# A 2-block transformer kernel on 8 cores: one more order of the same operations on every engine

### What does this kernel compute?

```python
x = x + L0_conv(_gn(x))                 # GroupNorm, 16 heads over the 49 tokens of an image, bias rpb
t = _to_tokens(x)
t = t + L1_attn(_ln_t(t))               # one causal head of 256 features over 49 tokens
t = t + L1_ffn(_ln_t(t))                # 4 experts, the best 2 of a token weighted

def L0_conv(x):
    q, k, v = split(x @ qkv_w.T + qkv_b)
    a = softmax(q * scale @ k.T + bias)
    return (a @ v) @ proj_w.T + proj_b

def L1_ffn(xf):
    w, idx = softmax(top2(xf @ gate_W + gate_b))
    expert = LN(relu(LN(xf @ W1[e] + b1[e]) * g1 + be1) @ W2[e] + b2[e]) * g2 + be2
    return sum(w * expert[idx]) + xf
```

### What does the change do?

Only the list is changed: the same entries stand in it, in another order, so the arithmetic, the tiles and the buffers stay. At the start the first pair's statistics go through before the second part's sums on VectorE, `masks` and `tail_masks` stand ahead of both, the fill of `v_pairs` and the low half of the projection weights (`proj_lo`) stand ahead of the first scores, and the loads of `xb` and of the second attention's weights are issued earlier. The centring of the second expert weights, `w2_center` and `w2_off`, moves from blocks 1 to 3 of the attention into the first expert block. At the end the 32-token tail (block 4) moves: its first product `h1:4:0` and its gate go behind products of block 3, and so do `gate_weights:4:0` and `turn_g:4:0`. In between, products of like tile shape (scores, v, attend) stand together in some places, and apart in others.

```diff
-load_xf:0:0 load_xf:0:1 load_w:0:0 load_w:0:1 load_w:0:7 zero_ffn:0:0 gn_square:0:0 gn_sums:0:0 load_w:0:2 masks:0:0
-zero_prob:0:0 group_mean:0:0 gn_stat:0:0 gn_square:0:1 gn_sums:0:1 zero_e2:0:0 gn_moments:0:0 gn_stat:0:1
-gn_moments:0:1 gn_rstd:0:0 gn_center:0:0 q_bias:0:0 gn_rstd:0:1 gn_scale:0:0 k_bias:0:0 qkv:0:0 gn_center:0:1 qkv:0:1
-v_bias:0:0 q_out:0:0 load_xf:1:0 qkv:0:2 load_xt:0:0 load_w:0:3 gn_scale:0:1 qkv:0:3 k_out:0:0 qkv:0:4 load_w:0:4
-q_out:0:1 proj_hi:0:0 k_out:0:1 qkv:0:5 q_out:0:2 qkv:0:6 q_out:0:3 gn_sums:1:0 gn_square:1:0 qkv:0:7 k_out:0:2
-v_bias_out:0:0 tail_masks:0:0 scores:0:0 proj_bias:0:0 k_out:0:3 residual_bias:0:0 v:0:0 add_rpb:0:0 row_max:0:0
-scores:0:1 shift:0:0 add_rpb:0:1 zero_v:0:0 exp:0:0 row_max:0:1 scores:0:2 y_product:0:0 sum_probs:0:0 shift:0:1
...
-scale_probs:1:0 u_out:0:0 b1_shift:0:0 w2_center:0:0 scores:1:3 u_out:0:1 exp:1:1 w2_center:0:1 score1:0:0
...
-z_rstd:3:0 gather:2:5 gate_copy:4:0 combine:3:0 h1:4:0 z_sq:3:1 store_out:2:0 h_out:3:4 z_rstd:3:1 gather:3:0
-turn_h:3:5 h1_sq:4:0 turn_h:3:6 h_out:3:5 combine:3:1 turn_h:3:7 z:3:2 h_out:3:6 gather:3:1 h_out:3:7 gate_weights:4:0
-gate_exp:4:0 z:3:3 h1_rstd:4:0 h1_scale:4:0 z_sq:3:2 be2_sum:3:1 z_rstd:3:2 z:3:4 z_sq:3:3 acc_start:3:1 combine:3:2
-z_rstd:3:3 gather:3:2 z:3:5 z_sq:3:4 combine:3:3 z_rstd:3:4 turn_g:4:0 gather:3:3 turn_h:4:0 turn_h:4:1 z_sq:3:5 z:4:0
-combine:3:4 h_out:4:0 z_rstd:3:5 gather:3:4 h_out:4:1 combine:3:5 g_out:4:0 gather:3:5 store_out:3:0 fold:4:0 z_sq:4:0
-z_rstd:4:0 base:4:0 combine:4:0 finish:4:0 store_out:4:0
+load_xf:0:0 load_xf:0:1 load_w:0:0 masks:0:0 load_w:0:1 tail_masks:0:0 group_mean:0:0 zero_ffn:0:0 gn_square:0:0
+load_xt:0:0 gn_sums:0:0 load_w:0:7 gn_stat:0:0 zero_e2:0:0 load_w:0:2 gn_moments:0:0 gn_square:0:1 gn_sums:0:1
+gn_rstd:0:0 load_w:0:3 zero_prob:0:0 gn_center:0:0 gn_stat:0:1 gn_scale:0:0 gn_moments:0:1 gn_rstd:0:1 q_bias:0:0
+v_bias:0:0 qkv:0:0 k_bias:0:0 gn_center:0:1 qkv:0:1 q_out:0:0 load_xf:1:0 load_w:0:4 qkv:0:2 zero_v:0:0 q_out:0:1
+gn_scale:0:1 qkv:0:3 k_out:0:0 qkv:0:4 proj_hi:0:0 qkv:0:5 k_out:0:1 qkv:0:6 gn_sums:1:0 gn_square:1:0 load_w:0:5
+q_out:0:2 v_bias_out:0:0 q_out:0:3 k_out:0:2 qkv:0:7 proj_bias:0:0 proj_lo:0:0 residual_bias:0:0 load_w:0:6 scores:0:0
+k_out:0:3 y_product:0:0 add_rpb:0:0 row_max:0:0 gn_stat:1:0 scores:0:1 gn_moments:1:0 shift:0:0 v:0:0 add_rpb:0:1
...
+h1:0:3 w2_center:0:0 ln1_norm:2:3 h1_rstd:0:1 h1_sq:0:2 t2:1:1 w2_off:0:0 gate:0:0 w2_center:0:1 h1_sq:0:3
...
+h_out:3:7 z:3:3 z_sq:3:2 gather:3:1 be2_sum:3:1 z_rstd:3:2 h1:4:0 acc_start:3:1 z_sq:3:3 base:4:0 combine:3:2
+z_rstd:3:3 z:3:4 h1_sq:4:0 gather:3:2 combine:3:3 z:3:5 h1_rstd:4:0 gather:3:3 h1_scale:4:0 z_sq:3:4 gate:4:0 z_sq:3:5
+turn_h:4:0 z_rstd:3:4 turn_h:4:1 gate_copy:4:0 z:4:0 gate_exp:4:0 combine:3:4 h_out:4:0 z_rstd:3:5 gather:3:4
+combine:3:5 h_out:4:1 gate_weights:4:0 gather:3:5 z_sq:4:0 z_rstd:4:0 store_out:3:0 turn_g:4:0 g_out:4:0 combine:4:0
+fold:4:0 finish:4:0 store_out:4:0
```

More of the change, by code:

```diff
@@ L141 @@
[L141 to L150, removed]
@@ L156 @@
[L156 to L165, removed]
@@ L166 @@
[L166 to L189, removed]
-attend:3:0 scale_probs:3:2 h_out:0:4 attend:3:1 out_hi:3:0 v1:2:1 out_hi:3:1 out_lo:3:0 ln2_norm:1:0 out_lo:3:1
@@ L191 @@
-scale_probs:3:3 mask1:2:0 turn_probs:3:4 be2_sum:0:0 v1_out:2:1 turn_probs:3:5 shift1:2:0 probs_out:3:4 acc_start:0:0
-turn_probs:3:6 probs_out:3:5 base:1:0 turn_probs:3:7 probs_out:3:6 turn_h:0:5 turn_h:0:6 probs_out:3:7 turn_xf:1:0
-h_out:0:5 turn_h:0:7 turn_xf:1:1 h_out:0:6 project:3:0 exp1:2:0 project:3:1 xf_hi:1:0 xf_hi:1:1 xf_lo:1:0 z:0:0
-residual:3:0 residual:3:1 ln1_rstd:3:0 z:0:1 z_sq:0:0 xf_lo:1:1 h_out:0:7 z_rstd:0:0 combine:0:0 attend:3:2 z_sq:0:1
-attend:3:3 turn_p1:2:0 ln1_shift:3:0 out_hi:3:2 z_rstd:0:1 z:0:2 out_hi:3:3 out_lo:3:2 ln1_norm:3:0 out_lo:3:3
@@ L201 @@
-xn1_lo:3:1 gather:0:3 xn1_out:3:3 xn1_lo:3:2 h1_sq:1:1 xn1_lo:3:3 load_t2:2:0 combine:0:4 u:3:0 h1_rstd:1:1 z_sq:0:5
-gather:0:4 h1:1:2 h1_scale:1:1 u_out:3:0 z_rstd:0:5 u:3:1 combine:0:5 h1:1:3 gather:0:5 u_out:3:1 ln2_stats:2:0
-h1_sq:1:2 h1:1:4 store_out:0:0 h1_sq:1:3 h1_rstd:1:2 ln2_rstd:2:0 score1:3:0 h1_sq:1:4 h1_rstd:1:3 h1_scale:1:2
-gate:1:0 mask1:3:0 h1_scale:1:3 ln2_shift:2:0 v1:3:0 shift1:3:0 ln2_norm:2:0 h1_rstd:1:4 h1:1:5 exp1:3:0 base:2:0
-h1_scale:1:4 sum1:3:0 turn_p1:3:0 gate_copy:1:0 h1_sq:1:5 v1:3:1 gate_weights:1:0 v1_out:3:0 h1_rstd:1:5 p1_out:3:0
@@ L211 @@
-z_sq:1:2 ln2_rstd:3:0 h1_scale:2:1 z_rstd:1:1 ln2_shift:3:0 ln2_norm:3:0 z_rstd:1:2 h1:2:2 combine:1:1 gather:1:1
-h1:2:3 combine:1:2 h1_sq:2:2 gather:1:2 z_sq:1:3 h1:2:4 h1_sq:2:3 z_rstd:1:3 gate:2:0 h1_rstd:2:2 combine:1:3
-h1_sq:2:4 h1_rstd:2:3 h1_scale:2:2 turn_xf:3:0 gate_copy:2:0 h1_rstd:2:4 h1:2:5 h1_scale:2:3 gather:1:3 h1_scale:2:4
-turn_xf:3:1 turn_h:2:0 xf_hi:3:0 turn_h:2:1 xf_hi:3:1 xf_lo:3:0 z:1:4 h1_sq:2:5 xf_lo:3:1 gate_weights:2:0
-gate_exp:2:0 h1_rstd:2:5 gate:3:0 h1_scale:2:5 z_sq:1:4 turn_h:2:2 gate_copy:3:0 z:1:5 h_out:2:0 z_rstd:1:4 h_out:2:1
@@ L221 @@
-h1:3:4 combine:2:1 z_rstd:2:2 z:2:3 ln2_stats:4:0 gather:2:1 h1_sq:3:4 combine:2:2 h_out:3:0 ln2_rstd:4:0 h_out:3:1
-be2_sum:2:1 turn_h:3:2 h1_rstd:3:4 z_sq:2:3 acc_start:2:1 turn_h:3:3 ln2_shift:4:0 h1:3:5 h1_scale:3:4 z_rstd:2:3
-h_out:3:2 gather:2:2 z:2:4 h_out:3:3 combine:2:3 ln2_norm:4:0 gather:2:3 h1_sq:3:5 turn_g:3:0 turn_xf:4:0 z_sq:2:4
-turn_xf:4:1 z:2:5 h1_rstd:3:5 xf_hi:4:0 z_rstd:2:4 h1_scale:3:5 combine:2:4 xf_hi:4:1 z:3:0 g_out:3:0 gather:2:4
-z_sq:2:5 xf_lo:4:0 xf_lo:4:1 z_rstd:2:5 be2_sum:3:0 gate:4:0 z_sq:3:0 acc_start:3:0 turn_h:3:4 z:3:1 combine:2:5
@@ new lines @@
+gn_scale:0:1 qkv:0:3 k_out:0:0 qkv:0:4 proj_hi:0:0 qkv:0:5 k_out:0:1 qkv:0:6 gn_sums:1:0 gn_square:1:0 load_w:0:5
+q_out:0:2 v_bias_out:0:0 q_out:0:3 k_out:0:2 qkv:0:7 proj_bias:0:0 proj_lo:0:0 residual_bias:0:0 load_w:0:6 scores:0:0
+k_out:0:3 y_product:0:0 add_rpb:0:0 row_max:0:0 gn_stat:1:0 scores:0:1 gn_moments:1:0 shift:0:0 v:0:0 add_rpb:0:1
+exp:0:0 row_max:0:1 be2_hi:0:0 scores:0:2 sum_probs:0:0 v_place:0:0 shift:0:1 v:0:1 add_rpb:0:2 y_hi:0:0
+scale_probs:0:0 exp:0:1 row_max:0:2 scores:0:3 v_place:0:1 sum_probs:0:1 shift:0:2 turn_probs:0:0 turn_probs:0:1
@@ new lines @@
+add_rpb:0:3 probs_out:0:0 scale_probs:0:1 exp:0:2 y_lo:0:0 row_max:0:3 probs_out:0:1 gn_center:1:0 shift:0:3
+turn_probs:0:2 sum_probs:0:2 probs_out:0:2 turn_probs:0:3 load_xf:2:0 attend:0:0 probs_out:0:3 gn_rstd:1:0
+w1_center:0:0 exp:0:3 attend:0:1 m_product:0:0 out_hi:0:0 out_hi:0:1 out_lo:0:0 sum_probs:0:3 project:0:0
+scale_probs:0:2 m_hi:0:0 out_lo:0:1 gn_scale:1:0 project:0:1 residual:0:0 qkv:1:0 scale_probs:0:3 m_lo:0:0
+turn_probs:0:4 q_out:1:0 residual:0:1 turn_probs:0:5 ln1_rstd:0:0 probs_out:0:4 turn_probs:0:6 gn_square:2:0
@@ new lines @@
+turn_probs:0:7 b2_center:0:0 ln1_rstd:0:1 qkv:1:1 probs_out:0:5 w1_off:0:0 probs_out:0:6 probs_out:0:7 ln1_shift:0:0
+gn_sums:2:0 attend:0:2 q_out:1:1 attend:0:3 out_hi:0:2 qkv:1:2 out_hi:0:3 ln1_norm:0:0 ln1_shift:0:1 out_lo:0:2
+ln1_norm:0:1 out_lo:0:3 project:0:2 w1_center:0:1 k_out:1:0 qkv:1:3 residual:0:2 w1_off:0:1 project:0:3 gn_stat:2:0
+k_out:1:1 b2_off:0:0 v:1:0 ln1_rstd:0:2 residual:0:3 v:1:1 v_place:1:0 gn_moments:2:0 ln1_rstd:0:3 gn_center:2:0
+gn_rstd:2:0 turn_xn1:0:0 v_place:1:1 scores:1:0 b1_center:0:0 load_xf:3:0 load_xt:1:0 turn_xn1:0:1 w1_sums:0:0
@@ new lines @@
+ln1_shift:0:2 ln1_shift:0:3 ln1_norm:0:2 add_rpb:1:0 ln1_norm:0:3 b1_off:0:0 gn_scale:2:0 b2_hi:0:0 turn_xn1:0:2
+turn_xn1:0:3 scores:1:1 row_max:1:0 xn1_out:0:0 xn1_out:0:1 qkv:2:0 add_rpb:1:1 shift:1:0 xn1_out:0:2 xn1_out:0:3
+xn1_lo:0:0 scores:1:2 gn_square:3:0 xn1_lo:0:1 xn1_lo:0:2 row_max:1:1 exp:1:0 qkv:2:1 xn1_lo:0:3 shift:1:1
+b1_shift:0:0 u:0:0 add_rpb:1:2 u:0:1 exp:1:1 row_max:1:2 u_out:0:0 sum_probs:1:0 scores:1:3 u_out:0:1 shift:1:2
+score1:0:0 q_out:2:0 sum_probs:1:1 q_out:2:1 scale_probs:1:0 v1:0:0 b2_lo:0:0 scale_probs:1:1 mask1:0:0 turn_probs:1:0
@@ new lines @@
+v1_out:0:0 turn_probs:1:1 probs_out:1:0 v1:0:1 add_rpb:1:3 probs_out:1:1 shift1:0:0 exp:1:2 row_max:1:3 turn_probs:1:2
+exp1:0:0 turn_probs:1:3 be2_lo:0:0 v1_out:0:1 shift:1:3 sum_probs:1:2 turn_p1:0:0 probs_out:1:2 qkv:2:2 p1_out:0:0
+probs_out:1:3 gn_sums:3:0 residual_bias:1:0 exp:1:3 attend:1:0 attend1:0:0 out_hi:1:0 k_out:2:0 attend:1:1 sum1:0:0
+qkv:2:3 out_lo:1:0 scale_probs:1:2 sum_probs:1:3 project:1:0 out_hi:1:1 t2:0:0 k_out:2:1 attend1:0:1 scale_probs:1:3
+out_lo:1:1 residual:1:0 turn_probs:1:4 project:1:1 turn_probs:1:5 t2:0:1 probs_out:1:4 ln1_rstd:1:0 turn_probs:1:6
@@ new lines @@
+probs_out:1:5 gn_stat:3:0 residual:1:1 store_t2:0:0 turn_probs:1:7 probs_out:1:6 attend:1:2 probs_out:1:7 scores:2:0
+ln1_shift:1:0 gn_moments:3:0 ln1_rstd:1:1 ln1_norm:1:0 attend:1:3 ln1_shift:1:1 add_rpb:2:0 w1_sums:0:1 gn_rstd:3:0
+ln1_norm:1:1 out_hi:1:2 out_hi:1:3 row_max:2:0 load_t2:0:0 scores:2:1 gn_center:3:0 gate_sums:0:0 b1_shift:0:1
+shift:2:0 v:2:0 gate_shift:0:0 gate_bias:0:0 gate_hi:0:0 gate_lo:0:0 out_lo:1:2 exp:2:0 out_lo:1:3 v:2:1 add_rpb:2:1
```

(21 more changed lines are left out.)

64 lines of the change are left out of this document (42 added, 22 removed).

### What did one profiled run look like?

One profiled execution on the slowest core, in us unless ns is written; L12 is line 12 of the kernel. 1 busy time (PEld: TensorE's weight loads), 2 busy tenths in 40 slices (PEclk: granted clock), 3 DMA queues, 4 the chain that ended last, 5 costly groups with the idle time before them and its releaser, 6 DMA issues. The chain is left out here.

```text
span 271.5 us, 6799 instructions; the slowest of 8 cores (270.4 to 271.5 us)
## 1 busy us (share of the span) xinstructions
PE 245.7 (90%) x2278; PEld 202.5 (75%) x2278; DVE 191.6 (71%) x511; ACT 203.6 (75%) x538; POOL 189.6 (70%) x200
## 2 busy tenths in 40 slices
...
GB/s 134 142 259 248 1 129 191 2 120 0 2 31 92 1 62 0 2 4 0 127 53 2 2 1 4 117 61 0 59 63 1 0 2 58 21 2 25 34 2 63
...
## 3 DMA queue, kind: packets, MB, share of 16 engines
...
...
## 5 line engine op out<-in xcount | busy, mean ns | idle before, releaser
L1081 PE MATMUL ring_ps<-w,h 128*128 128x256 f32 x192 | 45.3, 379 | 0.0
L2044 POOL TENSOR_TENSOR acc<-acc,tmp 128x256 f32<-128x256 f32 x48 | 35.1, 732 | 7.5 <-issue 1.8
L1081 PEld LDWEIGHTS ring_ps<-w,h 128*128 128x128 f32 x192 | 36.4, 190 | 5.1
L1977 POOL TENSOR_TENSOR logit<-logit,lmax 128x784 f32<-128x784 f32 x16 | 25.4, 1587 | 10.0 <-DVE lmax L1633 10.0
L1984 POOL TENSOR_TENSOR prob<-prob,rden 128x784 f32<-128x784 f32 x16 | 27.8, 1742 | 6.4 <-DVE rden L1642 6.4
L1889 POOL TENSOR_TENSOR z_r<-z_ss,minus_half 128x2 f32<-128x2 f32 (+1 forms) x25 | 17.4, 697 | 19.4 <-ACT z_sq_out L1397 19.3
L1397 ACT ACTIVATE z_sq_out<-ring_ps,root_eps 128x256 bf16<-128x256 f32 x48 | 22.3, 472 | 10.9 <-PE ring_ps L1081 10.0
L844 PE MATMUL ring_ps<-xn,wqkv 128*128 128x392 f32 (+2 forms) x80 | 26.8, 484 | 1.9 <-DVE xn L1612 1.9
L1855 DVE TENSOR_TENSOR z_s<-z_r,g_w 128x2 f32<-128x2 f32 x24 | 7.9, 327 | 28.1 <-POOL z_r L1889 22.6
L1340 ACT ACTIVATE h_sq_out<-ring_ps,root_eps 128x256 bf16<-128x256 f32 x48 | 22.7, 487 | 4.2 <-PE ring_ps L773 3.3
L1889 POOL TENSOR_TENSOR h_r<-h_ss,minus_half 128x2 f32<-128x2 f32 (+1 forms) x25 | 17.4, 699 | 8.9 <-ACT h_sq_out L1340 8.9
...
## 6 DMA issues: line engine op xcount, KB each, us to landing
...
```

The source lines that it names most:

```text
L1081: mm = pe.matmul(to[:, e * C:(e + 1) * C], h[:, row, tok], w2[:, row, :], start=False, stop=(e == 1 and c == CC - 1))
L1977: pool.tensor_tensor(logit[:, p % 2, :, :], logit[:, p % 2, :, :], lmax[:, p % 2, :].unsqueeze(2).to_broadcast([P, HEADS, N]), ALU.subtrac ...
L2044: pool.tensor_tensor(mine, mine, tmp[:, n % SLOTS, :], ALU.add).then_inc(combined.sem, 1)
```

### How fast was the old version?

| | us |
|---|---|
| time, median of 2 runs | 273.51 (273.49 to 273.52) |
| the profiled execution, its own time | 273.69 |
| its span, first to last instruction, slowest core | 271.5 |
| TensorE busy (PE) | 245.7, 90% |
| ScalarE busy (ACT) | 203.6, 75% |
| VectorE busy (DVE) | 191.6, 71% |
| GpSimd busy (POOL) | 189.6, 70% |

### What did the forecast say?

TensorE was taken to bound most of the kernel, leaving gains only where it idles. 1.5 + 2 + 0.5 - 0.7 - 0.5 = 2.8 us won, from 273.5 to 270.7 us, range 267.3 to 273.3.

### Faster or slower?

The kernel now needs 4.0% more time.

The kernel became slower: 285.07 us (median of 11 runs, 283.94 to 286.67) beside 273.84 us of the kernel before (10 runs), a ratio of 1.0402 with a 95% interval of 1.0377 to 1.0426. That is 11.2 us. The cores of the changed kernel end further apart than those before, at spans of 277.2 to 283.2 us, and the slowest of them sets the time.

The account below looks back on a forecast made before the run.

Parts of the forecast that it names:

- The idle time from 21 to 41 us: First block's softmax: half of TensorE's 3.95 us idle goes as the v_pairs fill and proj_lo leave, 2 us won.
- The start: First block's statistics: first moments go ahead of the second part's sums, q's first product starts near 8.8, about 1.5 us won.
- The centring of w2: Crowded attention blocks: moving the second expert weights' centring out of them may return 0.5 us.
- The middle: Middle of the kernel: slightly more changes between scores, v, attend and full-size products, charged at 0.5 us lost.
- The end: Tail's gate weights follow block 3's last combine, so the last link starts about 0.7 us later.
- The other side: Gate chain exposed, 3.4 us; later-load and mid-kernel VectorE waits eat the start's gains: about 277 us; over 2% slower: 0.04.

### Why was the prediction wrong?

The prediction was 270.7 us, 2.8 us won; the kernel took 285.07 us beside 273.84, so it lost 11.2.

**The main cause is the new order of the first image block.** With the first 173 entries of the list put back in their old order, and everything else left as changed, the kernel took 277.16 us: 7.9 of the 11.2 us came back. The trace puts the loss ahead of the store of the first block's tokens, issued at 89.73 us instead of 79.73; with those entries put back it was 81.58 (slowest cores). Compared with that kernel, up to this store TensorE idles 4.20 us more, and its same 714 matmuls are busy 3.95 us longer at a mean granted clock of 0.94 instead of 0.98. The other 2.9 us (277.16 beside 274.28 of the kernel before) stay with the rest of the list.

How the loss begins is shown: the token block and the second attention's weights load ahead of the second block's features. These loads alone, moved so in the kernel before, cost 7.8 us (282.07 beside 274.28). In the changed kernel VectorE stood 9.13 us at the sums over those features, ScalarE 3.89 us at their squares. As each engine takes its instructions in the list's order, the first softmax behind them began at 25.48 us instead of 20.81. TensorE ran dry, and its granted clock fell to 0.50: the v product took 3.66 us instead of 1.96. Within one execution the cores on which the sums began before 19 us stored the block at 83.8 to 84.6 us, those on which they began after 21.6 at 87.6 to 89.7. So the late load is part of the loss, and not all of it: before, the stores came at 78.6 to 79.7.

But the loads can't be put back alone: with only that, the changed kernel took 285.21 us, as slow as without. The new order has several operations that ask early for what comes late, and one hides another. With the features in time, ScalarE stood 6.90 us at the second biases. With these moved late as well, the kernel took 282.12 us, and TensorE stood 2.39 us for the second attention's weights. With that wait removed too it took 283.8 us, and now VectorE was full from 33 to 48 us, with operations held until GpSimd's ended. With VectorE and GpSimd in the old order on top, it took 285.65 us; there ScalarE ran the last exponential ahead of the attention's output, and TensorE idled 2.66 us. With the new loads kept and the waiting operations put late, it took 283.74. No such part gave more than 3 us; the whole first block gave 8.

What stays open: between the best of these, with the loads and the second biases put back (282.12 us), and the kernel with the whole first block put back (277.16) lie 5.0 us. Which of the other moved entries hold them was not isolated; nor was the choice of PSUM banks, which follows the order of the products and went back with it. The chain by way of ScalarE's output is read from a trace, not shown by a run.

Point by point:

- **The idle time from 21 to 41 us, 2 us won: this step failed, and carries the error.** It took TensorE's 3.95 idle us in the first block's softmax as something that would halve once the fill of `v_pairs` and `proj_lo`, the low half of the projection weights, left for idle time ahead of it. The fill left (12.79 us instead of 24.31); `proj_lo` did not, as it ran at 24.88, right ahead of the first softmax. And the step counted only what left this stretch. What entered it was not followed: earlier loads, and sums, products and biases that wait for later ones. TensorE idled 6.66 us there instead, and the clock of the stretch fell from 1.00 to 0.83.
- **The start, 1.5 us won: mis-sized.** The prediction let the first moments pass the second sums, and the first product of q follow. The moments did pass, and were copied at 6.81 instead of 7.88. But the mask copy, put ahead of the first sums, lasted until GpSimd's fills ended (2.52 us instead of 0.23), so this product started at 9.71, 0.62 us earlier and not 1.5. Even that holds for the slowest core alone: across the cores it started at 9.28 to 10.33 before, median 9.70, and at 9.71 or 9.72 after, so nothing was won. Nor did the rest of the block hang on that start: it hung on the second block's features.
- **The centring of w2, 0.5 us won: right in sign, as far as it was tried.** Putting it back among the attention blocks of the changed order, with the old loads, cost 3.2 us (288.4 beside 285.21).
- **The middle, 0.5 us lost: 1.7.** The charge was for more changes between product shapes. From the first store to the last expert product of block 3 the kernel took 182.1 us instead of 180.5. Which moves hold that was not tried.
- **The end, 0.7 us lost: 0.0.** From that product to the end of the tail's last sum it is 9.43 us after and 9.40 before. The tail's gate chain (275.22 to 278.62) does end just ahead of its use, as foreseen, and the last link starts 0.5 us later after that product than before; but it lasts 0.16 us instead of 0.62.
- **The other side.** The prediction named waits on the later loads and on VectorE as the way to 277 us, and gave a slowdown over 2% a chance of 0.04. It priced the gate chain at 3.4 us, which cost nothing, and the waits at no more than the gains of the start. The waits were the right way, and the profile before had a price for them: on its slowest core block 1's features landed at about 16.2 us with VectorE already waiting 3.43 us for them, and 1024 KB of weights and 392 KB of tokens were put ahead of them on a queue that moved 274 GB/s from 14 to 21 us. That is 1.45 MB, at this rate an estimated 5.3 us; the sums over them started 6.5 us later (22.77 beside 16.23).
